# Graph network kernel: VectorE masks the picked rows in two phases, and in the third TensorE picks 2 of 25 slots

**Profile.** One profiled execution on the slowest core, in us unless ns is written; L12 is line 12 of the kernel. 1 busy time (PEld: TensorE's weight loads), 2 busy tenths in 40 slices (PEclk: granted clock), 3 DMA queues, 4 the chain that ended last, 5 costly groups with the idle time before them and its releaser, 6 DMA issues. The chain is left out here.

```text
span 13332.0 us, 151724 instructions
## 1 busy us (share of the span) xinstructions
PE 8647.1 (65%) x46748; PEld 7560.8 (57%) x46749; DVE 5741.6 (43%) x6867; ACT 5076.1 (38%) x8646; POOL 7006.2 (53%) x6956
## 2 busy tenths in 40 slices
PE   5777777777776777778777764444444445555555
PEld 4777777666676777777666653333333334444444
DVE  3444444455553444444555543333333333333334
ACT  2444444433324444444343323333333333333333
POOL 3445445444425555554444436666666665555554
PEclk8888888888877888888888867767666767777776
DMA  2111111111101111111111111111111111111111
GB/s 55 33 33 31 33 33 31 30 28 29 28 23 32 33 31 33 33 31 32 28 29 28 28 30 42 41 43 41 42 42 42 42 41 38 35 35 35 35 35 27
DMA packets 391377, 455.57 MB, mean 34 GB/s; under 512 B 196464, under 2 KB 258631, under 8 KB 390804
## 3 DMA queue, kind: packets, MB, share of 16 engines
q0 software_dynamic: 220000, 164.28, 7.2%
q1 hardware_dynamic: 169378, 290.04, 7.0%
q10 hardware_dynamic: 1938, 0.49, 0.0%
HBM read 444.03 MB, written 10.27 MB: 34 GB/s over the span
## 5 line engine op out<-in xcount | busy, mean ns | idle before, releaser
L611 PE MATMUL banks<-split_sb,e_low_hot 128*128 128x400 f32 x20000 | 4732.8, 377 | 1051.9 <-issue 874.1
L611 PEld LDWEIGHTS banks<-split_sb,e_low_hot 128*128 128x128 f32 x20000 | 4034.1, 205 | 1330.7 <-issue 1216.6
L817 POOL DMA_INDIRECT big<-hn_table,src_i x3125 | 3311.6, 1060 | 1992.8 <-PEq L876 1076.6
L581 ACT ACTIVATE e_low_hot<-e_key_off 128x1536 fp32r<-128x1536 f16 x1000 | 1271.2, 1271 | 4233.2 <-remote 2326.5
L556 POOL DMA_INDIRECT big<-p_table,src_i x1875 | 1801.3, 961 | 1941.1 <-DVEq L710 1373.8
L556 POOL DMA_INDIRECT big<-h_table,src_i x1875 | 1802.3, 961 | 1913.6 <-DVEq L710 1370.6
L663 DVE TENSOR_REDUCE picked<-banks 128x48 f32<-128x1200 f32 x1000 | 1196.3, 1196 | 3635.7 <-remote 2243.8
L873 PE MATMUL banks<-hot,big 128*64 128x128 f32 x8550 | 1356.0, 303 | 2074.3 <-issue 1940.4
L873 PEld LDWEIGHTS banks<-hot,big 128*64 128x64 f32 x8550 | 1105.4, 153 | 2346.6 <-issue 2201.5
L972 DVE SCALAR_TENSOR_TENSOR hot<-dst_f,win_base,banks 128x1664 f32<-128x1664 f32 (+1 forms) x467 | 874.6, 1895 | 3221.7 <-remote 3003.1
L577 ACT ACTIVATE e_key_off<-e_key_in,node_off 128x384 f16<-128x384 f16 (+1 forms) x4000 | 1919.7, 550 | 113.7 <-DMA e_hi_in<-sel_dram 32.4
(11 more groups left out here) (191 smaller groups left out, 3889.0 us busy)
## 6 DMA issues: line engine op xcount, KB each, us to landing
e_wide<-in_edge SPq DMA_DIRECT2D x125, 800.0 KB
e_key_in<-sel_dram SPq DMA_DIRECT2D x250, 320.0 KB
e_hi_in<-sel_dram SPq DMA_DIRECT2D x250, 320.0 KB
big<-hn_table,src_i POOLq DMA_INDIRECT x3125
big<-p_table,src_i POOLq DMA_INDIRECT x1875
big<-h_table,src_i POOLq DMA_INDIRECT x1875
src_i<-in_src SPq DMA_DIRECT2D x375, 12.5 KB, 3.4
x<-in_x SPq DMA_DIRECT2D x1, 3136.0 KB, 12.2
```

The lines of the kernel that those rows point to most:

```text
L581: act.activation(low_hot[gr][:, :, :], off, ACT.Relu, bias=1.0, scale=-1.0).then_inc(low_made, 1)
L611: pe.matmul(o, low_hot[gr][:, h, e], split_sb[:, h:HI1 * HI2:HI2, part * H:(part + 1) * H], start=(h == 0 and part == 0), stop=False)
L817: pool.indirect_dma_start(buf[u][:, j, 0:F], None, table, bass.IndirectOffsetOnAxis(ap=src_i[u][:, j:j + 1], axis=0),).then_inc(gathered[u ...
```

**Old kernel.**

| | before |
|---|---|
| time, median of 3 | 13332.49 us (13327.95 to 13338.2) |
| the profiled execution | 13333.7 us, span 13332.0 us |
| busy: PE, PEld, DVE, ACT, POOL | 8647.1, 7560.8, 5741.6, 5076.1, 7006.2 us |
| gathers of phases 1 and 2 (1875 each) | 1801.3 and 1802.3 us busy |
| gathers of phase 3 (3125) | 3311.6 us busy |
| phase 1: stretch 80 to 4000 us | PE busy 2966.95, DVE 1861.51, ACT 1603.10 us; granted clock 0.84 |
| phase 3: stretch 8800 to 13000 us | PE busy 2068.71, DVE 1540.61, ACT 1418.32 us; granted clock 0.72 |

**Computes.**

```python
def layer0(x, src, dst, ...):                 # two mean aggregations over the edges
    h = x @ W_lin + b_lin
    h = tanh(mean_aggregate(h, src, dst) @ W1_agg + h @ W1_root + b1)      # 16 features
    return tanh(mean_aggregate(h, src, dst) @ W2_agg + h @ W2_root + b2)   # 64 features

def layer1(x, edge_attr, src, dst, ...):      # one sum over the edges, gated by the edge
    h_src = (x @ Wn.T + bn)[src]
    w = ssp(ssp(edge_attr @ We1.T + be1) @ We2.T + be2)   # ssp(v) = softplus(v) - log 2
    agg = segment_sum(h_src * w, dst)
    return ssp(agg @ Wc.T + bc) @ Wp.T + bp

x = layernorm(x + layer0(x)); x = layernorm(x + layer1(x))
```

**Modification.** In phases 1 and 2 the ninth product and its one-hot operand are gone, with the row broadcast from DRAM that it was made from; VectorE multiplies the candidates by a 0/1 mask and then sums them. In phase 3 slots 23 and 24 are no longer gathered: each takes 28 products of 448 columns (7 one-hot matrices, 2 parts, 2 banks), and VectorE masks and sums 14 candidates of 64 features. ScalarE makes the 7 one-hot matrices of a slot. The table of phase 3 is kept in SBUF as two parts, made while it is stored. The caller hands the edges over with the features first, so the transposes and the copies of phase 3 are gone. To make room, the node features between the layers go to DRAM and come back, and the two softplus buffers of the first gate layer become one. TensorE's order in a block of phase 3 was second layer (n+1), first layer (n+2), sum (n).

```diff
+GSEL = 2
+GLOW = 7
+GHIGH = NQ // GLOW
+GHALF = GHIGH // 2
+assert GLOW * GHIGH == NQ and GHALF * F <= 512
...
                     def pick(gr, n):
                         pe.wait_ge(low_made, NGR * n + gr + 1)
-                        pe.wait_ge(hi_made, NGR * n + gr + 1)
                         pe.wait_ge(pick_taken, NGR * n + gr + 1)
                         for k in range(SIZE[gr]):
                             e = slice(k * P, (k + 1) * P)
                             o = bank[BANK0[gr] + k][:, 0:PICK]
                             for h in range(HI2):
                                 for part in range(2):
-                                    pe.matmul(o, low_hot[gr][:, h, e],
-                                              split_sb[:, h:HI1 * HI2:HI2, part * H:(part + 1) * H],
-                                              start=(h == 0 and part == 0), stop=False)
-                            last = pe.matmul(o, hi_hot[gr][:, e], others[:, :, :], start=False, stop=True)
+                                    last = pe.matmul(o, low_hot[gr][:, h, e],
+                                                     split_sb[:, h:HI1 * HI2:HI2, part * H:(part + 1) * H],
+                                                     start=(h == 0 and part == 0), stop=(h == HI2 - 1 and part == 1))
                         last.then_inc(pick_psum, 1)
...
-                    def high_hots(gr, turn, u):
...
-                        dve.tensor_scalar(hi_hot[gr][:, :], hi_in[u][:, es], hi_key[:, :], None,
-                                          ALU.is_equal).then_inc(hi_made, 1)
-                    def take(gr, n):
+                    def high_hots(n, u):
+
+                        dve.tensor_tensor(high[u % 2][:, :, :],
+                                          sel_hi[:, bass.ds(n, 1), :].rearrange("p o j -> p (o j)").unsqueeze(2)
+                                          .to_broadcast([P, SEL, HI1]),
+                                          iota_row[:, 0:HI1].unsqueeze(1).to_broadcast([P, SEL, HI1]), ALU.is_equal)
+                        dve.drain()
+
+                    def take(gr, n, u):
+                        m = masked[gr % 2][:, 0:SIZE[gr], :]
+                        found = banks[:, BANK0[gr] * 512:(BANK0[gr] + SIZE[gr]) * 512].rearrange(
+                            "p (s c) -> p s c", c=512)[:, :, 0:PICK].rearrange("p s (a f) -> p s a f", f=H)
+                        mine = high[u % 2][:, AT[gr]:AT[gr] + SIZE[gr], :].unsqueeze(3).to_broadcast(
+                            [P, SIZE[gr], HI1, H])
                         dve.wait_ge(pick_psum, NGR * n + gr + 1)
-                        found = banks[:, BANK0[gr] * 512:(BANK0[gr] + SIZE[gr]) * 512].rearrange(
-                            "p (s c) -> p s c", c=512)[:, :, 0:PICK].rearrange("p s (a f) -> p s f a", f=H)
-                        dve.tensor_reduce(picked[:, AT[gr]:AT[gr] + SIZE[gr], :], found, AX.X,
-                                          ALU.max).then_inc(pick_taken, 1)
+                        dve.tensor_tensor(m.rearrange("p s (a f) -> p s a f", f=H), found, mine,
+                                          ALU.mult).then_inc(pick_taken, 1)
+                        dve.drain()
+                        dve.tensor_reduce(picked[:, AT[gr]:AT[gr] + SIZE[gr], :],
...
 
-                    def transposes(n, turn, u, q):
-                        if q == 0:
-                            pe.wait_ge(e_in[u], 16 * turn)
-                        a, b = GROUPS[q]
-                        for k in range(a, b):
-                            last = pe.transpose(pX[q % 2][:, (k - a) * P:(k - a + 1) * P],
-                                                x_e[u][:, k * P:(k + 1) * P], ident[:, :])
-                        last.then_inc(xT_psum, 1)
-                        if q == NG - 1:
-                            pe.wait_ge(xT_psum, NG * n + NG)
-                            pe.sem_inc(e_used, 1)
-
                     def first_layer(n, turn, u):
-                        transposes(n, turn, u, 0)
+                        pe.wait_ge(e_in[u], 16 * turn)
                         for q in range(NG):
-                            if q + 1 < NG:
-                                transposes(n, turn, u, q + 1)
                             cs, w = cols_of(q)
-                            pe.wait_ge(xT_made, NG * n + q + 1)
 
                             pe.wait_ge(u_made, NG * n + q + 1)
-                            pe.matmul(pZ[q][:, 0:w], we1_2[:, :], xT_e[:, cs], start=True,
+                            pe.matmul(pZ[q][:, 0:w], we1_2[:, :], xT_e[u][:, cs], start=True,
...
+                    def pick(n, s):
+                        pe.wait_ge(low_made, GSEL * n + s + 1)
+                        pe.wait_ge(pick_taken, GSEL * n + s + 1)
+                        for h in range(GLOW):
+                            for part in range(2):
+                                for c in range(2):
+                                    last = pe.matmul(bank[c][:, 0:GHALF * F], low_hot[:, h, :],
+                                                     hn_split[:, c * GHALF * GLOW + h:(c + 1) * GHALF * GLOW:GLOW,
+                                                              part * F:(part + 1) * F],
+                                                     start=(h == 0 and part == 0), stop=(h == GLOW - 1 and part == 1))
+                        last.then_inc(pick_psum, 1)
+
...
-                        second_layer(n + 1)
-                        if not isinstance(n, int) or n + 2 < NB:
+                        more = not isinstance(n, int) or n + 2 < NB
+                        if more:
                             first_layer(n + 2, turn_of(g, u) + 1, u % 2)
                         add_up(n, g, u)
-
-                    pe.wait_ge(e_pad, 2)
+                        pick(n + 1, 1)
+                        if more:
+                            second_layer(n + 2)
+                            pick(n + 2, 0)
...
+                    def low_hots(n, s, turn, u):
+                        if s == 0:
+                            act.wait_ge(keys_in[u], 16 * turn)
+                            act.sem_inc(waited, 1)
+                        act.drain()
+                        for h in range(GLOW):
+                            act.activation(key_off[:, h, :], key_in[u][:, s * P:(s + 1) * P], ACT.Abs,
+                                           bias=node_off[:, h:h + 1])
+                        act.drain()
+                        if not isinstance(n, int) or n + s > 0:
+                            act.wait_ge(pick_psum, GSEL * n + s)
+                        act.activation(low_hot[:, :, :], key_off[:, :, :], ACT.Relu, bias=1.0,
+                                       scale=-1.0).then_inc(low_made, 1)
+
...
+                        second_logs(n + 1)
+                        if not isinstance(n, int) or n + 2 < NB:
+                            first_logs(n + 2)
+                        low_hots(n + 1, 1, turn_of(g, u + 1), (u + 1) % 2)
+
                     first_logs(0)
-                    with act.Fori(0, NB - 1) as n:
...
+                    def take(n, s, u):
+                        if s == 0:
+                            dve.tensor_tensor(high[:, :, :],
+                                              gate_hi[:, bass.ds(n, 1), :].rearrange("p o j -> p (o j)").unsqueeze(2)
+                                              .to_broadcast([P, GSEL, GHIGH]),
+                                              iota_row[:, 0:GHIGH].unsqueeze(1).to_broadcast([P, GSEL, GHIGH]),
+                                              ALU.is_equal)
+                        found = banks[:, 0:1024].rearrange("p (c w) -> p c w", w=512)[:, :, 0:GHALF * F].rearrange(
+                            "p c (a f) -> p c a f", f=F)
+                        mine = high[:, s, :].rearrange("p (c a) -> p c a", c=2).unsqueeze(3).to_broadcast(
+                            [P, 2, GHALF, F])
+                        dve.drain()
+                        dve.wait_ge(pick_psum, GSEL * n + s + 1)
+                        dve.tensor_tensor(masked[:, :, :].rearrange("p (c a) f -> p c a f", c=2), found, mine,
+                                          ALU.mult).then_inc(pick_taken, 1)
+                        dve.drain()
+                        dve.tensor_reduce(buf[u][:, took + s, :], masked[:, :, :].rearrange("p a f -> p f a"), AX.X, ALU.add)
 
                     def make_hot(h, n, window, used):
...
                     def body(n, g, u):
                         more = not isinstance(n, int) or n + 2 < NB
+                        take(n + 1, 0, (u + 1) % 2)
                         add_up(n, g, u)
                         gates(n + 1)
                         if more:
                             first_activation(n + 2)
+                        take(n + 1, 1, (u + 1) % 2)
 
                     first_activation(0)
...
+                    dve.tensor_tensor(hn_split[:, a:b, F:2 * F], hn_o[g % 2][:, 0:b - a, :], t.bitcast(F32), ALU.subtract)
...
```

(106 more changed lines are left out.)

169 lines of the change are left out of this document (100 added, 69 removed).

**After the run.** The kernel now needs 15.4% more time.

The changed kernel took 15385.73 us (15379.38 to 15389.65, 8 runs) against 13332.67 us (13314.18 to 13338.2, 8 runs): a ratio of 1.1541, 95% interval 1.1529 to 1.1554. It is 2053 us slower.

A forecast was written before the change was run, and what follows sets the result against it. The prediction took TensorE to set the pace in phases 1 and 2 and phase 3 to stay equal: 13332 - 375 + 40, about 13000 us, range 12600 to 13450 us.

The forecast's parts named there:

- the gain and the loss: Phase 3, per block: two gathers fewer free 2.7 us, 13 transposes 1.9 us of TensorE; 56 products cost 11.7 us.
- If that is a shortage of instructions during the gathers: Phase 3: possible reason for TensorE's unexplained idle time in the sum, 16 us a block, while gathers were issued.
- the way to the other side: Phase 3: 56 products lengthen each block some 6 us, 750 us in all, to about 13700 us; slower had 0.26.
- In phases 1 and 2 TensorE sets the pace: Phases 1 and 2: ten products fewer in 250 blocks, 1.87 us each, 467 us in all; 375 us counted off.
- VectorE's second pass over the candidates comes while TensorE picks the next group: Phases 1 and 2: the second pass is mostly hidden, so most of the 467 us saving stays, 375 us.
- The 40 us for tables and the trip through DRAM: Whole kernel: splitting the table and taking the node features through DRAM adds 40 us.

**Why the prediction was wrong.**

The main cause: in phase 3 TensorE's late signals come only when the block's gathers are over, and the change put VectorE's mask of a pick that is signalled that late ahead of the gating and the sum of the block before. In 116 of 116 blocks that mask started after the end of the last gather, 7.0 us after it (median). Work that had lain under the gathers then ran behind them. GpSimd's mean idle time between the gathers of one block and the next went from 8.4 to 26.7 us, while a block's gathers went from 33.9 to 28.9 us: 13.3 us more a block, which on the 124 blocks from the first to the last sum is about 1650 us; phase 3 took 1637 us more, of 2053 us in all. (Both are means over 119 blocks, from the starts and ends of the gathers in the trace.) Exchanging two lines, so that VectorE masks after the sum, took 1178 us off phase 3, with all work kept; without the picks, and with all 25 slots gathered, that phase took 5073.3 us, less than the 5231.9 us before.

1. "I take the gain and the loss as about equal: nothing for phase 3." This step failed. The gain was there and larger than forecast (a block's gathers took 5.0 us less, not 2.7), but the loss was 18.3 us a block. I had priced the picks by TensorE's time, 11.7 us, and put that against an idle TensorE. With one plain load in place of the gathers the same products, one-hots and masks went through at 39.5 us a block, against 55.6, so it was not their own work that made the block so long.

2. "If that is a shortage of instructions during the gathers, 56 more products ahead of the sum push the sum past the gathers' end", named as the way to the other side, with 6 us a block and 13700 us. The direction was right and the size less than half of what came, 13.3 us. The sum did move past the gathers' end, and the number of products had a part in it: with 28 for 56, phase 3 fell by 922 us, and in 38 of 116 blocks the mask started before the gathers had ended. In the other 78 it started behind the last gather all the same, although the records of the pick had ended 16.5 us before (median). So it is the wait of VectorE on a late signal, and what stands behind that wait in VectorE's order, that set the time.

3. "In phases 1 and 2 TensorE sets the pace", so that ten products fewer take off 375 us. This step failed too. Those phases got 381 us longer. A ninth product put back per slot changed a phase by 0.1 to 0.3%, so the products lay in the shadow of the gathers: VectorE's answer to the last group started 2.6 us after the block's last gather before, 2.7 us after the change and 2.8 us with the ninth product back. TensorE's busy share had misled me: it was the largest group, but what ended most of GpSimd's idle time was VectorE at the end of the sum (1150.1 of 1574.4 us in 3000 us of phase 1 before).

4. "VectorE's second pass over the candidates comes while TensorE picks the next group." It holds for the groups that aren't waited for, but not for the last of the four, whose second pass takes 1.55 us; the phases got 1.5 us a block longer. Shortening the second pass of the last group by 1.3 us gave 157.5 us back in one phase, 1.3 us a block; shortening that of another group of the same size gave nothing in the other phase. The last group's answer is what the messages, and so the sum, wait for.

5. The 40 us for tables and the trip through DRAM: 27 us outside the three phases. Small and right in kind.

The Trainium skill, page "Perfetto Trace Analysis", section "Summary: the profiler window per engine type", says that a TensorE record ends at an estimated time and leaves out the travel of its semaphore. The trace agrees that the end of a record is not the moment at which its reader can start: from the recorded end of a pick's last product to the mask that waits for it the median was 0.04 us without gathers, and 16.0 us for the later pick under gathers in the run with half of the products.

Open: whether TensorE's products themselves run late under the gathers or only their signals and records, which would need a run that reads the results by another way; how the gathers hold them; and why the sum over masked candidates takes 1.93 us where the maximum took 1.20 us. With the exchanged lines phase 3 stays at 5690.5 us, where the same phase without picks took 5073.3 us on the other chip: there the last evacuation of the second layer starts 2.7 us after the last gather, 20.5 us after the record of its product, and the sum waits for it. No run moved it, so that this is the whole of the difference isn't shown.

**What to carry to other kernels.**

Before work is put on an engine that looks idle, read what ends the wait of the engine that starts each round, and ask whether the new work's signal will come before or after that moment; here ten products put back in each block were worth 4 to 11 us in a phase, and 1.3 us of VectorE in the last group were worth 157 us. An in-order engine must not wait for a late signal ahead of work that doesn't need it: two lines exchanged gave 1178 us. A TensorE record that has ended is no proof that its reader can go on: look at when the reader starts.

**What the runs showed of the hardware.**

While GpSimd issues indirect gathers (23 in 28.9 us), most of TensorE's signals raised late in that time reach their readers only after the last one. With half of the picks' products a mask started 16.6 us behind the records that it waited for in one block read from the trace, and 4.0 us after the last gather's record had ended (11548.19 to 11552.15 us); that mask started behind the last gather in 78 of 116 blocks, and with all products in 116 of 116, 7.0 us behind it (median). In phase 1, with 15 gathers a block, the answer to the last pick started 2.6 to 2.8 us behind the last gather, with eight or nine products a slot. ScalarE and VectorE, where they waited for the same signal, started within 0.05 us of each other in all 117 blocks compared, so it is the signal that is late and not its reader. With one plain load of as many bytes the lag was 0.04 us, although the same TensorE work was there.
